# Four-layer cross attention: the second layer's value and output weights loaded in halves, in two slots

## The diff under test

Loads 4 (Wv of the second pair) and 5 (Wq and Wo of the second pair) are cut into their halves. Half 0 of load 4 stays in SyncE's slot 1, and half 1 goes to slot 3, behind that slot's transposes of the low parts (`turn_low_g(3, 1)`). Half 0 of load 5 moves behind the same place in slot 6, and half 1 goes to slot 7, behind `turn_m(5, 0)`. Nothing else is changed, on any engine.

```diff
-            def load_mha(i):
+            def load_mha(i, parts=(0, 1)):
...
-                    for kc in range(KC):
+                    for kc in parts:
                         sp.dma_start(buf[:, kc, :], src[:, kc, :]).then_inc(load_m[i % 2], 16)
                 else:
-                    sp.dma_start(buf[:, 0, :], mha_w[w]["Wq"]).then_inc(load_m[i % 2], 16)
-                    sp.dma_start(buf[:, 1, :].rearrange("p (k n) -> p k n", n=D),
-                                 mha_w[w]["Wo"].rearrange("(k p) n -> p k n", p=P)).then_inc(load_m[i % 2], 16)
+                    if 0 in parts:
+                        sp.dma_start(buf[:, 0, :], mha_w[w]["Wq"]).then_inc(load_m[i % 2], 16)
+                    if 1 in parts:
+                        sp.dma_start(buf[:, 1, :].rearrange("p (k n) -> p k n", n=D),
+                                     mha_w[w]["Wo"].rearrange("(k p) n -> p k n", p=P)).then_inc(load_m[i % 2], 16)
...
                 if is_item(n):
                     turn_low_g(n, 1)
                 if n == 1:
-                    load_mha(4)
+                    load_mha(4, (0,))
+                if n == 3:
+                    load_mha(4, (1,))
                 if is_item(n - 2):
                     turn_m(n - 2, 0)
                 if n == 6:
-                    load_mha(5)
+                    load_mha(5, (0,))
+                if n == 7:
+                    load_mha(5, (1,))
```

## What the kernel has to compute

```python
q = hidden_states @ Wq                    # Wq 128 x 1024
k = encoder_hidden_states @ Wk            # Wk 256 x 1024
v = encoder_hidden_states @ Wv            # Wv 256 x 1024
logits = einsum('bhqd,bhkd->bhqk', q, k) * scale + col_bias
probs = softmax(logits)
out = einsum('bhqk,bhkd->bhqd', probs, v)
out = out @ Wo + bo + residual            # Wo 1024 x 128
```

## Baseline

| what | value |
|---|---|
| median of three runs | 274.3 us |
| profiled execution: its time, span of its slowest core (core 4) | 274.86 us, 273.1 us |
| spans of all cores | 267.4 to 273.1 us |
| TensorE matmul, VectorE, ScalarE, GpSimd busy, share of the span | 85%, 85%, 78%, 79% |
| from 65 to 90 us: TensorE, VectorE busy, granted clock | 24.03, 23.59 of 25 us, 1.00 |
| from 115 to 140 us: TensorE, VectorE busy, granted clock | 24.34, 23.75 of 25 us, 1.00 |
| chain that ended last: TensorE, VectorE, DMA | 65%, 10%, 8% |
| issue of load 4 (both halves), of load 5 (both halves) | 51.46 us, 121.14 and 122.03 us |

### Its profile

How to read it: one execution, slowest core, us unless ns; L and a number is a source line. 1 busy time by engine, 2 the same in 40 slices (tenths; PEclk the granted TensorE clock), 3 DMA queues, 4 the chain that set the end, 5 groups by cost and what they waited for, 6 DMA issues and landing times.

```text
span 273.1 us, 10740 instructions; the slowest of 8 cores (267.4 to 273.1 us)
## 1 busy us (share of the span) xinstructions
PE 231.2 (85%) x4072; PEld 196.0 (72%) x4072; DVE 231.3 (85%) x598; ACT 212.2 (78%) x450; POOL 216.5 (79%) x309
## 2 busy tenths in 40 slices
PE   1106965588999997999999999999999999899695
PEld 1104744376888986897888888988898889698584
DVE  3821699798999999999899999999899989857852
ACT  2585897296999997898889988997979798858522
POOL 8289779297999998699899997788997869675230
PEclk9999997797999999999999999999999999999979
DMA  3954722727599985979979989879988999999780
GB/s 93 263 150 153 189 48 50 170 82 130 95 146 174 163 156 106 149 103 240 177 143 136 138 140 114 158 80 163 130 152 137 143 112 169 158 143 148 125 166 19
DMA packets 118824, 37.62 MB, mean 138 GB/s; under 512 B 111955, under 2 KB 117185, under 8 KB 118773
## 3 DMA queue, kind: packets, MB, share of 16 engines
q1 hardware_dynamic: 118645, 36.93, 79.2%
q0 software_dynamic: 128, 0.00, 0.0%
HBM read 7.85 MB, written 0.52 MB: 31 GB/s over the span
## 4 chain that ended last, share of the span: by engine, by line
PE 65%; DVE 10%; DMA 8%; POOL 7%; issue 5%; SPq 3%; ACT 1%; POOLq 0%; ACTq 0%
PE ring L1381 39%; PE ring L1507 7%; PE ring L1578 7%; DMA turned<-p_parts 5%; PE ring L1562 3%; PE ring L1442 3%; PE ring L1457 2%; DMA turned<-in_mask_S_fk_dram 2%; DVE max_g L1170 2%; POOL wk_m L532 2%; DVE wv_g L1031 1%; PE ring L1424 1%; DVE k_four L1034 1%; DVE early L1245 1%; DVE probs_g L1177 1%
## 5 line engine op out<-in xcount | busy, mean ns | idle before, releaser
L532 POOL TENSOR_TENSOR p_parts_g<-probs_g,p_parts_g 128x640 f16<-128x640 f32 (+1 forms) x32 | 42.7, 1356 | 12.3 <-ACT probs_g L840 12.3
L532 POOL TENSOR_TENSOR p_parts<-probs_m,p_parts 128x462 f16<-128x462 f32 (+1 forms) x48 | 45.1, 944 | 8.8 <-ACT probs_m L899 8.8
L1381 PE MATMUL ring<-ctx_four,wk_m 128*128 128x308 f16 x192 | 34.2, 317 | 16.3 <-POOL wk_m L532 13.2
L1381 PE MATMUL ring<-wv_m,ctx_four 128*103 128x512 f16 (+1 forms) x144 | 36.8, 394 | 2.6 <-DVE wv_m L1031 2.6
L1381 PEld LDWEIGHTS ring<-ctx_four,wk_m 128*128 128x128 f16 x192 | 18.9, 103 | 23.0 <-issue 13.4
L745 ACT ACTIVATE q_m<-ring 128x512 f16<-128x512 f32 x32 | 19.0, 597 | 11.6 <-PE ring L1381 10.7
L1381 PEld LDWEIGHTS ring<-wv_m,ctx_four 128*103 128x103 f16 (+1 forms) x144 | 18.2, 131 | 13.0 <-issue 4.0
L893 ACT ACTIVATE p_parts<-probs_m 128x462 f16<-128x462 f32 (+1 forms) x48 | 26.1, 544 | 1.3 <-DMA turned<-p_parts 0.8
L532 POOL TENSOR_TENSOR v_tile<-v_copy,v_tile 103x512 f16<-103x512 f32 (+1 forms) x24 | 27.0, 1126 | 0.0
L1214 DVE TENSOR_REDUCE max_m<-ring 128x6 f32<-128x462 f32 (+1 forms) x48 | 26.4, 577 | 0.7 <-PE ring L1507 0.7
L1221 DVE TENSOR_TENSOR probs_m<-ring,max_m 128x462 f32<-128x462 f32 (+1 forms) x48 | 26.2, 574 | 0.0
(11 more groups left out here) (156 smaller groups left out, 659.8 us busy)
## 6 DMA issues: line engine op xcount, KB each, us to landing
st_m<-in_L_xattn_Wk_dram SPq DMA_DIRECT2D x4, 512.0 KB, 5.7
st_m<-in_L_xattn_Wv_dram SPq DMA_DIRECT2D x4, 512.0 KB, 4.2
st_m<-in_L_xattn_Wq_dram SPq DMA_DIRECT2D x2, 512.0 KB, 6.1
st_m<-in_L_xattn_Wo_dram SPq DMA_DIRECT2D x2, 512.0 KB, 9.0
v_fourth<-v_tile SPq DMA_DIRECT2D x8, 105.6 KB
p_tg<-p_parts_g SPq DMA_TRANSPOSE x48, 3.3
turned<-p_parts SPq DMA_TRANSPOSE x48, 4.3
out_dram<-x_nat SPq DMA_DIRECT2D x8, 64.0 KB, 2.9
```

The source lines that it names most:

```text
L532: return pool.tensor_tensor(out, in_, hi, ALU.subtract)
L1381: ins = pe.matmul(out, a(x), b(y), start=(i == 0), stop=(i == len(passes) - 1))
```

## Timing with the edit

New time over old: 1.075, so slower.

The changed kernel takes 295.01 us (median of 4 runs, 294.77 to 295.64) against 275.05 us of the kernel before (median of 4, 274.08 to 276.53): 20.0 us more, a ratio of 1.075 on record, with a 95% interval of 1.071 to 1.079 (the two medians alone give 1.073). It is slower. The profiled execution took 294.77 us; its cores span 290.0 to 292.9 us, and core 3 is the slowest.

The account below looks back on a forecast made before the run. The prediction took TensorE and VectorE as both nearly full where the change acts, so VectorE's stalls bound the kernel. Stalls of 13.5 and 8.6 us, less 1 caught up, plus 2 for restarts, gave 23 us more: 297 us, range 289 to 304.

Parts of the forecast that it names:

- TensorE and VectorE are full, so a stop of VectorE stops the kernel: Where the change acts, both engines are busy over 23.5 of 25 us, so little of a VectorE stop is caught up.
- No deadlock: Up to the late issue in slot 3, SyncE waits for nothing that needs VectorE's work after 71.2 us.
- The first stall: At scaling of half (4, 0), VectorE waits from 71.2 us until late half 1 lands at 84.7: 13.5 us.
- The second stall: At load 5, VectorE waits from 132.7 us until half 1, issued at 135.3, lands at 141.3: 8.6 us.
- A restart at a lower clock: TensorE, idle for some 10 us twice, may restart at a lower clock: about 2 us more.
- VectorE may catch up about 1 us: VectorE may win back about 1 us of the time it stood still.
- At most some tenths: Transposes the second 512 KB delayed at 122 us come earlier; TensorE's gapless chain of waits limits the gain to some tenths.
- The sum: Both stalls, less catching up, plus the restart: 13.5 + 8.6 - 1 + 2 = 23 us, for 297 us.
- The other side: SyncE runs further ahead of VectorE, late halves land in time, no stall: 274 us; faster by over 1% given 0.01.

## Review

### Why the prediction was right, and where its sizes were off

**The main cause.** The change makes VectorE stand still twice, for 12.3 to 12.7 us and for 6.9 to 7.9 us on every core, because it waits for the semaphore count of a whole weight load before it reads the first half, while the second half is now issued after VectorE gets there. On the slowest core that is 12.5 + 7.7 = 20.2 us, and the kernel went from 275.05 to 295.01 us, 20.0 us more (ratio 1.075, 1.071 to 1.079). With each transfer left where the change put it, and a semaphore for each half so that VectorE waits only for what it reads, the kernel took 275.25 us beside 276.43 us of the kernel before, a ratio of 0.997 (0.993 to 1.002). So the loss hangs on that wait, and not on the late transfers.

**TensorE and VectorE are full, so a stop of VectorE stops the kernel.** It held. TensorE idled for 12.04 us at the first stall, until VectorE went on and wrote `o_ng`, its next input. With only load 4 (Wv) cut, one wait of 12.7 us on the slowest core came with a rise of 12.2 us (288.58 beside 276.43 us); with only load 5 (Wq and Wo) cut, a wait of 7.9 us came with 6.8 us (283.21 us; ratio 1.022, 1.013 to 1.031).

**No deadlock, since SyncE needs nothing from VectorE up to the late issue.** It held: SyncE issued half 1 of load 4 at 78.41 us while VectorE had stood since 69.8 us.

**The first stall, forecast as 13.5 us, is 12.5 us.** On the slowest core the issue came 8.6 us after VectorE instead of 9.3, and VectorE went on 3.9 us after it instead of 4.2.

**The second stall, forecast as 8.6 us, is 6.9 to 7.9 us.** On the slowest core the delay of the issue was right (2.5 us, forecast 2.6; 1.8 to 3.2 on the eight cores); the landing was taken as 6 us, chosen from a range of 4 to 9 us, and VectorE went on 5.2 us after the issue (4.7 to 5.2). The range came from halves that were issued in pairs; both halves that are now issued alone landed sooner than the median of their kind on the core that had been read (3.7 to 4.0 us beside 4.2, and 4.7 to 5.2 beside 9.0).

**A restart at a lower clock, forecast as about 2 us in all.** The mechanism is right and the size a little low. After the first stall the granted clock is 0.61 from 82 to 90 us (1.00 from 60 to 70 us, ahead of it), and six matmuls with 512 columns take 2.68 us instead of 1.46. The Trainium skill, "TensorE: Matmul & The Clock Gate", Part 1, section "What's actually happening", tells that a gate sets the clock by how busy TensorE has lately been; the fall after 12 us of idling agrees. After the second stall the granted clock is 0.59 from 150 to 158 us, and the stretch to the next scaling step takes 28.4 us in both kernels that have this stall and 26.9 us in the three that have not, so 1.5 us. After the first, VectorE waits 1.2 to 1.8 us for TensorE on all eight cores at a place where no core of a kernel without that stall waits. Together that is about 3 us. How much of it is the clock and how much the empty queue of work behind a stall was not separated.

**"VectorE may catch up about 1 us".** It did not show: behind the stalls no stretch is shorter than before, except the one ahead of (5, 0), the first half of load 5, and that one is as short without any stall (26.6 us).

**"At most some tenths" for spreading the traffic: this step was mis-sized.** VectorE's stretch from its second half of load 4 to its first half of load 5 takes 27.0 to 29.1 us on the cores of the kernel before, and 26.5 to 27.1 us on the cores of all three kernels that issue load 5 in halves: 1.4 us less on the median core. With only load 4 cut, where load 5 goes out whole, it is 26.6 to 28.7 us. The mechanism that had been named, transposes delayed by the second 512 KB, is what the traces show: the two transposes issued next take 4.5 to 6.8 us in SyncE's queue behind a whole load and 3.2 to 4.3 us behind a half, and TensorE waits 0.4 to 2.0 us for turned probabilities on 9 of 16 cores with a whole load and on none of 24 with halves. The forecast was read from one core, core 4, on which TensorE has no such wait there; five of the other seven have it. Without the stalls the gain does not show in the total: the kernel with a wait for each half has it, but its late half of load 4 goes out among the transposes of slot 3, TensorE waits 0.8 to 3.4 us there for turned probabilities on all eight cores, and the stretch around it takes 33.9 us on the median core instead of 32.2. (With only load 5 cut that stretch took 33.4 us with nothing changed up to there, so the size is uncertain.)

**The sum.** It was 23 us, for 297 us; measured is 20.0 us, and 295 us. The stalls account for 22.1 - 20.2 = 1.9 us of the difference. The smaller terms missed in both directions and mostly cancel, by luck: the restart was 1 us more, the catching up of 1 us did not come, and the spread traffic gave 1.4 us. A rest of about 2 us is left. The metric takes the slowest core, which lay 3.5 us above the median core on the average of twelve executions before and 1.6 us on that of four after, and this difference is as large as the rest; no run isolates it.

**The other side did not happen.** SyncE did not run further ahead of VectorE: the late half came after VectorE on all eight cores.

### What to carry to other kernels

When a transfer is cut into parts that are issued at different times, look first at what the readers' semaphore counts: a wait for the whole makes the last part's issue the time of the first part's use, and here that turned a change that moves no byte away into 20 us. To price it, set the reader's start beside the planned place in the issuing engine's order, in the trace of the kernel before; the gap plus one landing gave 13.5 and 8.6 us where 12.5 and 7.7 us were measured. Look at more than one core for small terms: core 4 alone hid a wait that five of eight cores had. Give each part a semaphore of its own, which made the loss vanish here: the Trainium skill, "DMA: Bandwidth & Descriptors", section "Two DMAs through the same engine are not ordered", warns that completion has no fixed order across transfers, so a smaller count on a shared semaphore would not tell which part is there (no run here shows that).

### What the runs showed of the hardware that had not been expected

The time between two of VectorE's scaling steps is the same to a few hundredths on all cores where nothing disturbs it. From the first to the second half of load 5 it is 26.88 or 26.89 us on all eight cores of the three kernels that have no second stall, and from the second half of load 4 to the first half of load 5 it is 26.62 to 26.64 us on all eight cores of the changed kernel. The spread between cores, 267.4 to 273.1 us before, comes from the stretches up to the first half of load 5: from the second half of load 5 to the end all eight cores take 113.1 to 113.6 us.

The cores of the changed kernel lie closer together (290.0 to 292.9 us) than those of the kernel before, so in the profiled executions the slowest core lost less (19.8 us) than the median core (22.2 us). The spans on record for all executions point the same way: the slowest core lies 0.6 to 2.3 us above the median core in the four of the changed kernel (1.6 on average), and 1.4 to 5.3 us in twelve of the kernel before (3.5 on average). Part of the 22.2 us is chance, too: the median core took 269.4 us in the profiled execution before, and 269.9 to 272.8 us in those twelve. Why the cores lie closer together after the stalls stays open.

The transposes issued just behind a load took longer in SyncE's queue when the load was larger: two of them took 4.5 to 6.8 us behind both halves of load 5 (1024 KB), and 3.2 to 4.3 us behind one half (512 KB).
